# A transformer layer on one core: where its side products stand between scores and value products

### What is the reference?

```python
x = L0_attn_x                                   # (8, 512, 128)
x = x + attn(layernorm(x))
x = x + ffn(layernorm(x))

def attn(x):                                    # 16 heads of 8
    q, k, v = (layernorm_per_head(x @ W + b) for each of q, k, v)
    probs = softmax(einsum('bqhd,bkhd->bhqk', q, k) * 8 ** -0.5)
    return einsum('bhqk,bkhd->bqhd', probs, v) @ Wo + bo

def ffn(x):                                     # hidden 384, integer weights / 127
    return (silu(x @ wg.T) * (x @ wu.T)) @ wd.T
```

### Which lines change?

Side pieces may be cut into single steps (one of three products of a gate or up piece, one of twelve of the down piece), and a unit has two places for them: before the value product and behind it. Both tables are written anew, and so is VectorE's order in the loop turns.

```diff
-SIDE = {0: ["a_v/0", "a_rq"], 1: ["a_v/123"], 2: ["a_rk"], 3: ["b_Wo/012"], 4: ["b_Wo/3", "e_q/01"], 5:
-        ["e_q/23"], 6: ["e_k/012"], 7: ["b_x2T", "e_k/3"], 8: ["b_g0"], 9: ["b_u0", "b_g1"], 10: ["b_g2"], 11:
-        ["b_u1"], 12: ["b_u2"], 13: ["b_d/0"], 14: ["b_d/12"], 15: ["b_d/3"]}
+SIDE = {0: (["a_v/0"], ["a_rq"]),
+        1: (["a_v/123"], []),
+        2: (["a_rk"], []),
+        3: (["b_Wo/012"], []),
+        4: (["e_q/0", "b_Wo/3", "e_q/1"], []),
+        5: (["e_q/23"], []),
+        6: (["e_k/01"], ["e_k/2"]),
+        7: (["b_x2T", "e_k/3"], []),
+        8: ([], ["b_g0"]),
+        9: (["b_u0"], ["b_g1"]),
+        10: (["b_g2"], []),
+        11: (["b_u1/01"], ["b_u1/2"]),
+        12: ([], ["b_u2"]),
+        13: ([], ["b_d/012"]),
+        14: (["b_d/34"], ["b_d/5"]),
+        15: (["b_d/6789AB"], [])}
...
-FIRST_SIDE = {1: ["a_v"], 5: ["a_rq"], 6: ["a_rk"], 7: ["e_q"], 8: ["e_k"]}
+FIRST_SIDE = {1: (["a_v/0"], []),
+        3: (["a_v/12"], []),
+        4: ([], ["a_v/3"]),
+        5: ([], ["a_rq"]),
+        6: (["a_rk"], ["e_k/012", "e_q/0", "e_k/3", "e_q/123"])}
...
+def steps_in(name):
+
+    return {"g": 3, "u": 3, "d": NT * NF, "r": 1, "x": 1}.get(name[2], NT)
...
                 for u in range(NU):
...
                     scores_of(i, u)
...
+                    for part in before:
+                        piece(part, i, occupants_before(phase, i, whole(part)) if steps_of(part)[0] == 0 else [])
                     if u >= 1 or phase != "first":
                         times_v(i, u - 1)
-                    for part in todo:
-                        piece(part, i, occupants_before(phase, i, whole(part)) if tiles_of(part)[0] == 0 else [])
+                    for part in behind:
+                        piece(part, i, occupants_before(phase, i, whole(part)) if steps_of(part)[0] == 0 else [])
...
+                if early:
+                    ln1_stats(i + 2)
                 if behind:
                     take_sums(i - 1, 1)
-                if early:
-                    ln1_stats(i + 2)
                 fill_v(i, 1)
                 if ahead:
+                    affined(i + 1, 0)
                     centred_v(i + 1)
                 if behind:
                     divide(i - 1, 1)
                     turn_heads(i - 1)
                 if ahead:
-                    affined(i + 1, 0)
                     affined(i + 1, 1)
-                    first_part(i + 1)
-                    second_part(i + 1)
                 if behind:
                     ln2_stats(i - 1)
                 if early:
                     centred(i + 2, 0)
+                if ahead:
+                    first_part(i + 1)
                 if behind:
                     ln2_apply(i - 1)
                 if ahead:
-                    sums_v(i + 1)
+                    second_part(i + 1)
                 if behind:
                     copy_x2T(i - 1)
-                take_sums(i, 0)
                 if early:
                     centred(i + 2, 1)
+                take_sums(i, 0)
+                if ahead:
+                    sums_v(i + 1)
                 if behind:
                     silu(i - 1, 0, side[:, BANK["b_g0"], :])
...
-                    sums_qk(i + 2)
                 if behind:
                     silu(i - 1, 1, side[:, BANK["b_g1"], :])
+                if early:
+                    sums_qk(i + 2)
...
                     silu(i - 1, 2, side[:, BANK["b_g2"], :])
+                divide(i, 0)
+                if behind:
                     times_up(i - 1, 2, side[:, BANK["b_u2"], :])
-                divide(i, 0)
                 if ahead:
                     rsqrt_end(i + 2)
                 if early:
                     heads_normed(i + 2)
+                if behind:
+                    result(i - 1)
                 if ahead:
                     fill_v(i + 1, 0)
-                if behind:
-                    result(i - 1)
```

More of the change, by code:

```diff
@@ L82, with steps_of @@
 PART_DMAS = sum(len(p) for p in PLACES)
-SIDE = {0: ["a_v/0", "a_rq"], 1: ["a_v/123"], 2: ["a_rk"], 3: ["b_Wo/012"], 4: ["b_Wo/3", "e_q/01"], 5:
-        ["e_q/23"], 6: ["e_k/012"], 7: ["b_x2T", "e_k/3"], 8: ["b_g0"], 9: ["b_u0", "b_g1"], 10: ["b_g2"], 11:
-        ["b_u1"], 12: ["b_u2"], 13: ["b_d/0"], 14: ["b_d/12"], 15: ["b_d/3"]}
+SIDE = {0: (["a_v/0"], ["a_rq"]),
[14 more added lines that the diff above has]
+        15: (["b_d/6789AB"], [])}
 BANK = {"a_v": 0, "a_rq": 1, "a_rk": 0, "b_Wo": 1, "e_q": 0, "e_k": 1, "b_x2T": 0, "b_g0": 0, "b_u0": 1,
         "b_g1": 0, "b_g2": 1, "b_u1": 0, "b_u2": 0, "b_d": 0}
-FIRST_SIDE = {1: ["a_v"], 5: ["a_rq"], 6: ["a_rk"], 7: ["e_q"], 8: ["e_k"]}
+FIRST_SIDE = {1: (["a_v/0"], []),
[3 more added lines that the diff above has]
+        6: (["a_rk"], ["e_k/012", "e_q/0", "e_k/3", "e_q/123"])}
 BANK.update({"f_q": BANK["e_q"], "f_k": BANK["e_k"]})
-ALL_TILES = "0123"
 def whole(part):
     return part.split("/")[0]
-def tiles_of(part):
-    return [int(t) for t in (part.split("/") + [ALL_TILES])[1]]
+def steps_in(name):
+    return {"g": 3, "u": 3, "d": NT * NF, "r": 1, "x": 1}.get(name[2], NT)
+def steps_of(part):
+    name, _, which = part.partition("/")
+    return [int(k, 16) for k in which] if which else list(range(steps_in(name)))
 PHASES = {"first": "fae", "loop": "abe", "near": "ab", "last": "b"}
@@ L123, in pieces_of @@
 def pieces_of(phase):
-    return [whole(p) for u in range(NU) for p in slots_of(phase).get(u, [])
-            if p[0] in PHASES[phase] and tiles_of(p)[0] == 0]
+    return [whole(p) for u in range(NU) for place in slots_of(phase).get(u, ([], [])) for p in place
+            if p[0] in PHASES[phase] and steps_of(p)[0] == 0]
 def sequence_of(piece, i):
@@ L860, in piece @@
             def piece(part, i, occupants):
-                name, tiles = whole(part), tiles_of(part)
-                opens, closes = tiles[0] == 0, tiles[-1] == NT - 1
+                name, steps = whole(part), steps_of(part)
+                opens, closes = steps[0] == 0, steps[-1] == steps_in(name) - 1
                 what = name[2:]
@@ L868, in piece @@
                         pe.wait_ge(xT_loaded, 16 * (b + 1))
-                    for t in tiles:
+                    for t in steps:
                         last = strips(bank[:, t * D:(t + 1) * D], xT[:, t * P:(t + 1) * P],
@@ L890, in piece @@
                     j = int(what[1])
-                    pe.wait_ge(x2T_done, b + 1)
                     w = "gu".index(what[0])
[L893 to L896, removed]
+                    if opens:
+                        pe.wait_ge(x2T_done, b + 1)
+                        if isinstance(b, int) and b == 0 and j == 0:
+                            pe.wait_ge(gu_high, w + 1)
+                            pe.wait_ge(gu_low, w + 1)
+                    for n in steps:
+                        wp, xp = PRODUCTS[n]
                         last = strips(bank, gu_parts[:, w, wp, j, :], x2T_parts[:, xp, :],
                                       start=(n == 0), stop=(n == len(PRODUCTS) - 1))
-                    last.then_inc((g_filled, u_filled)[w], 1)
+                    if closes:
+                        last.then_inc((g_filled, u_filled)[w], 1)
                 else:
@@ L902, in piece @@
                         pe.wait_ge(h_done, NF * (b + 1))
[L903 to L906, removed]
+                    for k in steps:
+                        t, j = k // NF, k % NF
+                        last = strips(bank[:, t * D:(t + 1) * D], hT[:, j, t * P:(t + 1) * P], wdT[:, j, :],
+                                      start=(j == 0), stop=(j == NF - 1))
                     if closes:
@@ L979, in turn @@
                         pe.wait_ge(stackB_loaded, 16 * STACK_DMAS * (i + 1))
-                    todo = [p for p in slots_of(phase).get(u, []) if p[0] in PHASES[phase]]
+                    before, behind = ([p for p in place if p[0] in PHASES[phase]]
+                                      for place in slots_of(phase).get(u, ([], [])))
                     scores_of(i, u)
```

### What did one profiled run look like?

The page is one execution under the profiler, slowest core; times in us unless marked ns, Lnnn a source line. Parts: engine busy times, 40 slices in busy tenths (PEclk is TensorE's granted clock), DMA queues, the critical chain, the costliest instruction groups (busy, mean ns, idle before and its releaser), DMA issues.

```text
span 325.8 us, 10322 instructions
## 1 busy us (share of the span) xinstructions
PE 298.4 (92%) x4002; PEld 132.1 (41%) x4002; DVE 242.7 (75%) x631; ACT 269.2 (83%) x300; POOL 48.6 (15%) x93
## 2 busy tenths in 40 slices
PE   7887958899999999999999999999998998899996
PEld 7873321233243434343343325433432342233576
DVE  5998997298869997799859886989667663264365
ACT  3529959999988998999989998999898998999411
POOL 7610200041004100140004100410031100200020
PEclk9999998999999999999999999999999999999999
DMA  7444140235004410523024300350022303000000
GB/s 206 122 138 140 34 161 4 67 115 146 2 7 162 156 41 3 158 99 97 0 97 157 100 0 32 98 183 10 2 98 99 99 2 114 19 0 2 34 3 32
DMA packets 21716, 24.76 MB, mean 76 GB/s; under 512 B 2096, under 2 KB 17712, under 8 KB 21680
## 3 DMA queue, kind: packets, MB, share of 16 engines
q1 hardware_dynamic: 21104, 23.59, 23.1%
q10 hardware_dynamic: 576, 0.69, 0.7%
HBM read 15.36 MB, written 8.65 MB: 74 GB/s over the span
## 4 chain that ended last, share of the span: by engine, by line
PE 51%; ACT 22%; DVE 13%; issue 10%; DMA 2%; ACTq 0%; POOL 0%; SPq 0%; DVEq 0%; POOLq 0%
PE oacc L931 21%; ACT probs L784 21%; PE side L857 15%; PE scores L916 9%; PE side L850 3%; DVE v_c L1109 2%; DMA y<-in_x 2%; DVE qk_f L1224 1%; DVE qk_c L1109 1%; PE scores L1017 1%; DVE on_t L1287 1%; ACT th L750 1%; PE scores L811 1%; DVE rinv L1283 1%; PE side L1017 1%
## 5 line engine op out<-in xcount | busy, mean ns | idle before, releaser
L784 ACT ACTIVATE probs<-scores 128x1536 f32<-128x1536 f32 (+1 forms) x256 | 248.4, 1024 | 27.6 <-PE scores L916 24.1
L931 PE MATMUL oacc<-probs,vaug 128*32 128x512 f32 x1024 | 137.6, 609 | 8.7 <-DVE sums_t L1275 3.7
L916 PE MATMUL scores<-qst,kst 32*128 32x512 f16 x512 | 50.9, 388 | 9.5 <-ACT probs L784 8.2
L602 POOL TENSOR_SCALAR ve<-mv 128x4 f32<-128x4 f32 (+1 forms) x17 | 4.0, 236 | 228.9 <-DVE v_c L1109 134.6
L931 PEld LDWEIGHTS oacc<-probs,vaug 128*32 128x32 f32 x1024 | 20.4, 108 | 43.0 <-ACT probs L784 30.7
L916 PEld LDWEIGHTS scores<-qst,kst 32*128 32x128 f16 x512 | 13.0, 91 | 56.9 <-ACT probs L784 51.0
L857 PE MATMUL side<-x2T_parts,gu_parts 128*32 128x512 f16 x504 | 33.6, 379 | 0.4 <-DVE x2T_parts L1315 0.4
L857 PE MATMUL side<-wqkv,xT 128*32 128x128 f32 x736 | 27.2, 273 | 0.9 <-DMA xT<-in_xT 0.9
L857 PEld LDWEIGHTS side<-wqkv,xT 128*32 128x32 f32 x736 | 21.0, 110 | 16.8 <-issue 15.5
L857 PEld LDWEIGHTS side<-x2T_parts,gu_parts 128*32 128x32 f16 x504 | 14.0, 96 | 28.9 <-issue 10.1
L1328 DVE TENSOR_TENSOR hT<-side,ga 128x512 f32<-128x512 f32 x23 | 15.9, 690 | 11.4 <-PE side L857 11.2
(11 more groups left out here) (161 smaller groups left out, 292.1 us busy)
## 6 DMA issues: line engine op xcount, KB each, us to landing
parts_dram<-parts SPq DMA_DIRECT2D x16, 256.0 KB, 2.5
qst<-parts_dram SPq DMA_DIRECT2D x15, 256.0 KB, 2.8
kst<-parts_dram SPq DMA_DIRECT2D x15, 256.0 KB, 3.0
x_res<-in_x SPq DMA_DIRECT2D x8, 256.0 KB, 3.6
parts_dram<-parts SPq DMA_DIRECT2D x16, 128.0 KB, 2.1
x_in<-in_x SPq DMA_DIRECT2D x7, 256.0 KB, 2.9
xT<-in_xT SPq DMA_DIRECT2D x7, 256.0 KB, 2.7
out_dram<-y SPq DMA_DIRECT2D x7, 256.0 KB, 2.1
```

Source lines behind the costliest of these rows:

```text
L784: act.activation(out, src, ACT.Exp).then_inc(exp_done, 1)
L916: last = pe.matmul(scores[:, j if j < TRIPLE else TRIPLE + u % 2, :], kst[r, g, kt * P:(kt + 1) * P], qst[r, g, :], start=True, stop=True)
L931: last = pe.matmul(oacc[STRIP * j:STRIP * (j + 1), :], vaug[:, kt, NG * g + j, :], probs[:, kt, j, :], start=first, stop=last_of_half)
```

### How fast was the old version?

| | |
|---|---|
| time, median of 3 runs | 327.84 us (327.63 to 328.03) |
| the profiled execution | span 325.8 us, first to last instruction; its own time is given only as one of the three runs, 327.63 to 328.03 us |
| TensorE busy | 298.4 us, 92% of the span |
| ScalarE busy | 269.2 us, 83% |
| VectorE busy | 242.7 us, 75% |
| exponentials (L784), 256 | 248.4 us busy, 27.6 us idle before them |
| value products (L931) | 137.6 us busy; longest wait, for VectorE's `sums_t`: 3.7 us, once |
| chain that ended last | PE 51%, ACT 22%, DVE 13%, issue 10% |

### What happened to the run time?

The edit saved 2.3% of the run time.

The changed kernel took 320.58 us (median of four runs, 319.44 to 321.11) beside 327.74 us for the kernel before on the same chip: a ratio of 0.9771, 95% interval 0.9752 to 0.9791. The profiled execution's span went from 325.8 to 319.1 us.

What follows compares the result with a forecast made beforehand. Two engines, ScalarE and TensorE, were taken as nearly full in a 34.92 us loop turn, with at most some 1.7 us a turn to win. Sum: 327.84 - 2.4 (loop turns) - 1.7 (turn 0) = 323.8 us, range 319.5 to 327.8.

Steps and rivals of the forecast that it cites:

- 2.4 us in six loop turns: Loop turns: filled gaps less two waits for VectorE's results leave about 0.4 us a turn, over six turns 2.4 us.
- 1.7 us in turn 0: Turn 0: keys' transposes move ahead of a 1.06 us value product, unit 1 sheds v product work: about 1.7 us earlier.
- The filled gap: Loop turns, between scores and value product: a side piece there wins about 0.1 us in each of about ten units.
- two losses of 0.45 us: Loop turns, units 2 and 7: transposes wait for v_c and the cast-delayed second norm, about 0.45 us each, partly inside old gap.
- The long unit 6: Turn 0, unit 6: all q and k products there stretch the unit, but inside the old wait; no size given.

### Why the prediction held in direction and range, and which of its steps failed

The forecast was 323.8 us, from 2.4 us in six loop turns and 1.7 us in turn 0; the kernel came to 320.58 us, ratio 0.9771 (0.9752 to 0.9791). That this lies within the range is partly luck, as errors of opposite sign met: in the profiled execution the loop turns gave 5.8 us and the last turn, to which the forecast gave nothing, 1.15 us, while turn 0 gave 0.04.

**The main cause.** Most of the gain lies in the loop turns, 34.93 to 33.97 us each, and comes from the new places and VectorE's new order together. Each without the other makes the kernel slower, although the new turn 0 stays: the places with the old order took 331.94 us against 328.02 before (ratio 1.0117), the new order with every piece behind its value product 329.90 us (1.0067). TensorE takes its work in the order written. When a side piece stands in front of the value product, its bank has to be read first and the sums of the value product's bank may be transposed later; when it stands behind, the other way round. With the places and the old order TensorE waited 0.94 us for `v_c` and 0.87 us for `qk_c`, and the exponentials behind the first of these waits idled 0.98 us; with the new order and every piece behind, it waited 0.61 and 0.41 us for the transposed sums. Giving the places only two of the moves (first-norm statistics ahead of the first transpose of the sums, the reading of the k product ahead of the second) took the kernel from 331.94 to 323.77 us.

The other half is not settled as cleanly. With every piece behind its value product and these two moves taken out of the new order, the kernel still took 329.74 us: unit 1 came back from 2.67 to 2.00 us, but unit 9 grew from 3.03 to 3.31, as TensorE now waited 0.45 us there for the first gate, ahead of which VectorE took the sums of v's squares. So more than the two moves makes the new order slow without the places; which other move, was read from the trace and not run by itself.

**The last turn, which the forecast left out.** Its 1.15 us come from the places alone: it took 33.28 or 33.29 us in every kernel with them, whatever VectorE's order, and 34.44 or 34.45 in every one without. Of this 0.66 us lies in unit 14 (2.66 to 2.00 us), which passed three steps of the down piece on to unit 15; the stretch behind the last exponential stayed 19.6 us long.

**The filled gap was a right mechanism, its spread wrong.** The forecast was that a side piece put between scores and value product fills TensorE's gap there, for 0.1 us in each of ten units. Most units could not shrink, as their two exponentials already set them at 1.94 to 2.0 us, or 2.30 with a tanh; unit 11, the forecast's own example, took 2.30 us before and after. The gain of a loop turn sits in unit 3 (0.39 us), 9 (0.22), 6 (0.16) and 7 (0.13). Only unit 6 shows the gap by itself: it fell from 2.14 to 1.98 us in every kernel with the new places and in none without. The kernel before and the changed one, TensorE's timeline of unit 6, its scores, the value product (before: its weight load) and the k piece:

```profile
143.55 0.40 PE L916 MATMUL scores<-qst,kst 32*128 32x512 f16 x4
...
144.03 0.16 PEld L931 LDWEIGHTS oacc<-probs,vaug 128*32 128x32 f32 x8 [0.39 <-ACT probs L784]
...
144.92 0.84 PE L857 MATMUL side<-wqkv,xT 128*32 128x128 f32 x24
```

```profile
141.53 0.40 PE L940 MATMUL scores<-qst,kst 32*128 32x512 f16 x4
...
141.85 0.65 PE L878 MATMUL side<-wqkv,xT 128*32 128x128 f32 x16
...
142.31 1.04 PE L955 MATMUL oacc<-probs,vaug 128*32 128x512 f32 x8
```

Unit 3 the forecast did not name. In the kernel before, the output projection there waited until VectorE had read the turned q out of its bank (TensorE's weight load):

```profile
138.83 0.59 PEld L857 LDWEIGHTS side<-wo,onT 128*32 128x32 f32 x24 [1.05 <-DVE qk_f L1224]
```

With q read earlier and no piece moved, unit 3 fell from 2.37 to 2.14 us, or 1.98 where the transposes of the sums stood early as well; with the places and the old order it was 2.22, in the changed kernel 1.98.

**The step that failed in the loop: two losses of 0.45 us.** Against its gain the forecast set two waits a turn: the keys' transposes, asked for 1.06 us earlier, were to wait for `v_c`, and the second norm's for a 1.50 us cast that now stands ahead of that norm. Ten times 0.1 us less twice 0.45 leaves 0.1; it went on with 0.4, as the losses were to lie partly in the old gap, without a figure for that. Measured, the first waited 0.18 us (unit 2 grew by 0.08 us), because `v_c` ended 4.6 us after the turn's first scores instead of 5.6. The second did not wait. The cast took 0.69 us in its new place, and there it fills time in which VectorE had waited for GpSimd, in the kernel before 0.46 us ahead of the second norm:

```profile
145.80 1.12 DVE L1093 TENSOR_SCALAR x2n<-x,mv,rs 128x128 f32<-128x128 f32 x4 [0.46 <-POOL rs L604]
```

The old 1.50 us was no property of the cast: GpSimd ran a product at the same time. In the kernel before it took 0.69 us too in a later turn, where no GpSimd operation ran beside it:

```profile
244.90 0.69 DVE L1248 CAST parts<-qk_f 128x1024 f16<-128x1024 f32 x1
```

GpSimd's timeline in the kernel before, next to the cast of 139.53 us, and in the changed one where the cast now stands (141.70 us):

```profile
139.21 1.27 POOL L615 TENSOR_TENSOR x_bo<-x_res,bo_row 128x512 f32<-128x512 f32 x1
```

```profile
141.17 1.25 POOL L625 TENSOR_TENSOR rs<-ve,neg_half 128x4 f32<-128x4 f32 x1
```

The Trainium skill, "SBUF — State Buffer", section "Who interferes with whom", says that a VectorE cast in its two-port mode and a GpSimd instruction exclude each other, and whichever issued first holds the shared ports to its end. The first pair agrees: the cast began at 139.53, after the product, which ended at 140.48, and was done only at 141.03. The second does not, and here the measurement decides: the cast ran its 0.69 us within the recorded 1.25 us of the small 128x4 operation.

So the loop term was too small, 0.4 us a turn where 0.96 was measured.

**The step that failed in turn 0: 1.7 us.** The forecast took the keys' transposes for what VectorE's run of work waited on, so that asking for them earlier would bring the transposed sums, for which TensorE waits, 1.7 us earlier. VectorE's timeline in the kernel before, then in the changed one, and GpSimd's product beside it in each:

```profile
38.70 0.81 DVE L1224 TENSOR_SCALAR qk_f<-side,k_aff 128x512 f32<-128x512 f32 x1 [0.24 <-PE side L850]
39.64 1.34 DVE L1248 CAST parts<-qk_f 128x1024 f16<-128x1024 f32 x1
41.02 1.23 DVE L1252 TENSOR_TENSOR parts<-qk_f,parts 128x1024 f16<-128x1024 f32 x1
...
46.34 0.71 DVE L1275 STREAM_TRANSPOSE sums_t<-oacc 128x512 f32<-128x512 f32 x1
```

```profile
38.65 0.80 DVE L1251 TENSOR_SCALAR qk_f<-side,k_aff 128x512 f32<-128x512 f32 x1
39.59 0.69 DVE L1275 CAST parts<-qk_f 128x1024 f16<-128x1024 f32 x1
40.31 1.94 DVE L1279 TENSOR_TENSOR parts<-qk_f,parts 128x1024 f16<-128x1024 f32 x1
...
46.27 0.71 DVE L1302 STREAM_TRANSPOSE sums_t<-oacc 128x512 f32<-128x512 f32 x1
```

```profile
39.40 1.04 POOL L608 TENSOR_TENSOR v_sq<-v_c 128x512 f32<-128x512 f32 x1
```

```profile
39.67 1.51 POOL L629 TENSOR_TENSOR v_sq<-v_c 128x512 f32<-128x512 f32 x1
```

VectorE had been idle for 0.24 us there, so an earlier piece could win little more: it was occupied by its own earlier work. The cast became 0.65 us shorter and the subtraction behind it 0.71 us longer, as GpSimd's product, which had begun ahead of the cast, now began behind it and ran on beside the subtraction. Counted from the turn's first exponential (24.47 us before, 24.72 in the changed kernel), the transpose of the sums starts at 21.55 us instead of 21.87, 0.32 earlier; in all seven kernels of this case that have the new turn 0 it lies between 21.52 and 21.55. The long unit 6 only moved the wait (2.0 to 3.9 us there, 5.3 to 4.1 in unit 9).

What became of these 0.3 us differs between kernels with the same turn 0, and with it TensorE's granted clock, which fell behind the wait at different moments or, in one, not at all: turn 0 took 36.87 us before, 36.83 in the changed kernel, 36.47 in the kernel with the new turn 0 alone, and from 35.89 to 37.00 in all seven. By its time the kernel with the new turn 0 alone gained 0.85 us (327.17 beside 328.02; 0.9975, 0.9961 to 0.9989). Where the rest of that comes from stays open.

**The cuts** into single steps, which the forecast gave no price, are worth nothing: with both taken back the kernel took 320.21 us (0.9759, 0.9742 to 0.9776).

### What carries over to other kernels?

Where one in-order engine feeds another, the place of a piece on the first and the order of the readers on the second are one decision: move both, as here either half alone was slower, by 1.2% and 0.7%. Before pricing a piece that comes earlier, look at how long its reader was idle: in turn 0 that was 0.24 us, and 0.32 of the 1.7 forecast was won there. And an operation's time in the rows holds what ran beside it, so one that moves may change its length, as the cast did from 1.50 to 0.69 us.

### What did the runs show of the hardware?

In turn 0 TensorE waits for the sums and then, in most of these executions, finds its clock lowered for some microseconds. The windows of the changed kernel, and of the kernel with the new places and only two of VectorE's moves (stretch: us, busy us and instructions of PE, PEld, DVE, ACT, POOL, then the granted clock, DMA share, GB/s):

```profile
47.00:50.00 3.00, 2.88 (x16) 0.50 (x20) 2.81 (x7) 0.85 (x2) 0.00 (x0) 0.58 0.22 77
```

```profile
47.00:50.00 3.00, 2.39 (x24) 0.36 (x16) 2.83 (x7) 1.85 (x2) 0.00 (x0) 1.00 0.11 37
```

In both, TensorE had stood idle for the same 1.90 us before it. In the first the granted clock was 0.58 over these three microseconds, that is mostly the 1.2 GHz level, and value products took 1.64 and 1.86 us; in the second it stayed at 1.00 (2.4 GHz), and they took 1.06 and 1.07. Turn 0 was 36.83 us long in the one and 35.89 in the other. Of the seven kernels with the new turn 0, each with this wait of 1.90 us, the other five saw the clock fall as well. What decides between the two was not tried.
